# Cross-attention with the context standing in TensorE, softmax sums by VectorE tile adds

### What is the reference?

```python
# x: (16, 64, 256); context: (16, 1601, 256); 8 heads of 64
q = (x @ Wq).reshape(b, n, HEADS, DIM_HEAD).transpose(0, 2, 1, 3)
k = (context @ Wk).reshape(b, m, HEADS, DIM_HEAD).transpose(0, 2, 1, 3)
v = (context @ Wv).reshape(b, m, HEADS, DIM_HEAD).transpose(0, 2, 1, 3)
scores = jnp.einsum('bhnd,bhmd->bhnm', q, k) * scale
attn = jax.nn.softmax(scores, axis=-1)
out = jnp.einsum('bhnm,bhmd->bhnd', attn, v)
out = out.transpose(0, 2, 1, 3).reshape(b, n, HIDDEN)
return out @ Wo + bo
...
x = x + _L0_xattn_ref(_layernorm(x, axis=-1), ctx_1024, ...)
x = x + _L0_attn_ref(_layernorm(x, axis=-1), ...)   # self-attention over 64 rows
x = x + _L0_ffn_ref(_layernorm(x, axis=-1), ...)    # quantised feed-forward
```

### Which lines change?

In `pv` the context tile becomes the operand that stands in TensorE (the loaded weights) and the probabilities move through it in 512 columns: six products per tile instead of twelve, and an accumulator that has the 256 context features on the partitions in two banks. Even and odd batches use two banks each. The column of ones in the context is gone: VectorE adds the tiles of probabilities in a PSUM bank (`add_p`), ScalarE and VectorE split the result, and four products with a block of ones (`sums`) give the sums on the partitions of the heads. The accumulator isn't turned or normalised any more; the reciprocals of the sums are applied where the heads are taken out. The turned maxima, the sums and the head outputs go to the other batch's accumulator banks. In the last batch GpSimd takes all splits of the probabilities, where VectorE took every other one.

```diff
-        acc_n = prob[:, :, NT - 2:NT, :].rearrange("p a t q -> p a (t q)").rearrange("p a (j d) -> p a j d", j=NJ)
+        sum_hi, sum_lo = (t[:, :, KD - 1, :] for t in (acc_hi, acc_lo))
+        p_sum = move_ps
...
-                    if t < NT - 1 and (more_n or t % 2 == 1):
+                    if t < NT - 1:
                         split_p(b, par, t + 1)
...
+            def split_sum(b, par):
+                act.wait_ge(added, b * NA + NA)
+                act.activation(sum_hi[:, par, :], p_sum[:, :], ACT.Copy).then_inc(sum_hi_ok, 1)
+            def split_acc(b, par, k):
+                act.wait_ge(pv_ok, b * NT + NT)
+                if k == KD - 1:
+                    act.wait_ge(sums_ok, b + 1)
+                act.activation(acc_hi[:, par, k, :], acc_ps[2 * par + k][:, :], ACT.Copy).then_inc(acc_hi_ok, 1)
...
-            def normalise(b, par):
-                for j in range(NJ):
...
-                    dve.reciprocal(rinv[:, par, j:j + 1], acc_ps[j][:, D:D + 1]).then_inc(rinv_ok, 1)
...
+            def add_p(b, par, t):
+                n = cols(t)
+                dve.wait_ge(exp_ok, b * NT + (t + 1))
...
+                dve.tensor_tensor(p_sum[0:n, :], prob[0:n, par, 0, :] if t == 1 else p_sum[0:n, :], prob[0:n, par, t, :],
+                                  ALU.add).then_inc(added, 1)
+            def split_sum(b, par):
+                dve.wait_ge(sum_hi_ok, b + 1)
+                dve.tensor_tensor(sum_lo[:, par, :], p_sum[:, :], sum_hi[:, par, :].bitcast(F32), ALU.subtract
+                                  ).then_inc(sum_lo_ok, 1)
+            def invert(b, par, from_):
+                dve.wait_ge(sums_ok, b + 1)
+                dve.reciprocal(rinv[:, :, par, :], from_[:, 0:NJ * S].rearrange("p (j r) -> p j r", j=NJ)
+                               ).then_inc(rinv_ok, 1)
...
-                    dve.tensor_scalar(heads[rows, 2 * m:2 * m + 2, bass.ds(pair * 2 * S, 2 * S)]
+                    dve.tensor_tensor(heads[rows, 2 * m:2 * m + 2, bass.ds(pair * 2 * S, 2 * S)]
                                       .rearrange("p j (b q) -> p j b q", b=2),
-                                      from_[rows, :, :, h * S:(h + 1) * S], 1.0, None,
+                                      from_[rows, :, :, h * S:(h + 1) * S], rinv[rows, 2 * m:2 * m + 2, :, :],
                                       ALU.mult).then_inc(heads_ok, 1)
...
                     if t < NT - 3:
                         shift(b, par, t + 3)
                     elif more_n:
                         shift(b + 1, 1 - par, t + 3 - NT)
-                    if t in (1, 2) and not starts(b):
-                        split_acc(b - 1, 1 - par, t - 1, move_ps)
...
+                    if t in (1, 3) and not starts(b):
+                        split_acc(b - 1, 1 - par, t // 2)
+                    if t == 0 and not starts(b):
+                        split_sum(b - 1, 1 - par)
+                    if t == 3 and not starts(b):
+                        invert(b - 1, 1 - par, acc_ps[2 - 2 * par])
+                    if t < NT - 1:
+                        add_p(b, par, t + 1)
...
-                        if t % 2 == 0 and t < NT - 1:
-                            split_p(b, par, t + 1)
...
-                parts = ((pt_hi, cn_hi, DA), (pt_lo, cn_hi, DA), (pt_hi, cn_lo, D))
-                for j in range(NJ):
...
-                        last = pe.matmul(acc_ps[j][:, 0:w], p_t[0:n, h, j * P:(j + 1) * P], c_n[0:n, t, 0:w],
+                for k in range(KD):
+                    for i, (c_n, p_t) in enumerate(((cn_hi, pt_hi), (cn_hi, pt_lo), (cn_lo, pt_hi))):
+                        last = pe.matmul(acc_ps[2 * par + k][:, :], c_n[0:n, t, k * P:(k + 1) * P], p_t[0:n, h, :],
                                          start=(t == 0 and i == 0), stop=(t == NT - 1 and i == 2), skip_group_check=True)
...
-            def turn_acc(b, par, k, o):
...
+            def sums(b, par, o):
+                pe.wait_ge(sum_lo_ok, b + 1)
+                pe.wait_ge(sides_ok, 1)
+                for i, s in enumerate((sum_hi, sum_lo)):
+                    for h in range(2):
+                        last = pe.matmul(o[:, 0:NJ * S], sides[:, h * DH:h * DH + P],
+                                         s[:, par, :].rearrange("p (j h r) -> p h j r", j=NJ, h=2)[:, h],
+                                         start=(i == 0 and h == 0), stop=(i == 1 and h == 1), skip_group_check=True)
+                last.then_inc(sums_ok, 1)
```

More of the change, by code:

```diff
@@ L39, in perceiver_layer @@
     NG = len(GR)
-    DA = D + 2
     AH, AD = 16, D // 16
@@ L77, in perceiver_layer @@
         ct_lo = sb("ct_lo", [P, KD, MP], F32R)
-        cn_hi = sb("cn_hi", [P, NT, DA], F32R)
-        cn_lo = sb("cn_lo", [P, NT, DA], F32R)
+        cn_hi = sb("cn_hi", [P, NT, D], F32R)
+        cn_lo = sb("cn_lo", [P, NT, D], F32R)
         qp_hi = sb("qp_hi", [P, 2, KD, NQ], F32R)
@@ L92, in perceiver_layer @@
         row_top = sb("row_top", [P, NJ])
-        rinv = sb("rinv", [P, 2, NJ])
+        rinv = sb("rinv", [P, NJ, 2, S])
         stats = sb("stats", [P, RT, 6])
@@ L123, in perceiver_layer @@
         bias_k2 = sb("bias_k2", [P, KD, 2])
-        ones = sb("ones", [P, P])
+        sides = sb("sides", [P, 2 * P], F32R)
+        ones = sides[:, P:2 * P].bitcast(F32)
         w_abs = sb("w_abs", [P, 3, 2])
@@ L238, in perceiver_layer @@
         pt_lo_ok = sem("pt_lo_ok")
-        pt_lo_odd_ok = sem("pt_lo_odd_ok")
         pv_ok = sem("pv_ok")
-        acc_ok = sem("acc_ok")
+        added = sem("added")
+        sum_hi_ok = sem("sum_hi_ok")
+        sum_lo_ok = sem("sum_lo_ok")
+        sums_ok = sem("sums_ok")
         rinv_ok = sem("rinv_ok")
-        acc_n_act = sem("acc_n_act")
-        acc_n_dve = sem("acc_n_dve")
-        acc_turned = sem("acc_turned")
         acc_hi_ok = sem("acc_hi_ok")
@@ L270, in perceiver_layer @@
         masks_ok = sem("masks_ok")
+        sides_ok = sem("sides_ok")
         causal_ok = sem("causal_ok")
@@ L294, in starts, with more_than_one @@
             return isinstance(b, int) and b == 0
-        def last_batch(b):
-            return isinstance(b, int) and b == NB - 1
+        def more_than_one(b):
+            return not (isinstance(b, int) and b < 2)
         NF = 2 * KD
+        NA = NT - 1
         LEAD = 4
@@ L325, in perceiver_layer @@
         y_first = [ps[0], None, ps[1], None]
-        last_pair = [b[:, :].rearrange("p (j b r) -> p j b r", j=2, b=2) for b in acc_ps[2:4]]
-        move_pair = move_ps[:, :].rearrange("p (j b r) -> p j b r", j=2, b=2)
+        last_pair = [b[:, :].rearrange("p (j b r) -> p j b r", j=2, b=2) for b in acc_ps[0:2]]
+        loop_pair = [b[:, :].rearrange("p (j b r) -> p j b r", j=2, b=2) for b in (acc_ps[3], acc_ps[2])]
         block = ctx.enter_context(nc.Block())
@@ L420, in _ @@
             sp.wait_ge(pv_ok, (NB - 2) * NT + 4)
+            sp.wait_ge(added, (NB - 2) * NA + 3)
             load_ffn(0, "w_gate")
@@ L423, in _ @@
             sp.wait_ge(pv_ok, (NB - 2) * NT + 8)
+            sp.wait_ge(added, (NB - 2) * NA + 7)
             load_ffn(1, "w_up")
             batch(NB - 1, False, False)
-            sp.wait_ge(acc_turned, (NB - 1) * KD)
+            sp.wait_ge(sums_ok, NB - 1)
             load_ffn(2, "w_down")
@@ L441, in _ @@
             pool.memset(nhalf[:, :], -0.5).then_inc(pads_ok, 1)
-            pool.memset(cn_hi[:, :, D:D + 1].bitcast(F32), 1.0).then_inc(pads_ok, 1)
-            pool.memset(cn_hi[:, :, D + 1:DA].bitcast(F32), 0.0).then_inc(pads_ok, 1)
             pool.wait_ge(ident_ok, 1)
@@ L457, in split_n @@
                 pool.wait_ge(n_hi_ok, b * NG + g + 1)
-                pool.tensor_tensor(cn_lo[0:n, lo:hi, 0:D], raw_n[0:n, g % 2, 0:hi - lo, :],
-                                   cn_hi[0:n, lo:hi, 0:D].bitcast(F32), ALU.subtract).then_inc(n_lo_ok, 1)
+                pool.tensor_tensor(cn_lo[0:n, lo:hi, :], raw_n[0:n, g % 2, 0:hi - lo, :],
+                                   cn_hi[0:n, lo:hi, :].bitcast(F32), ALU.subtract).then_inc(n_lo_ok, 1)
             def split_p(b, par, t):
@@ L498, in _ @@
             pool.memset(own[:, :], 1.0).then_inc(masks_ok, 1)
-            pool.memset(ones[:, :], 1.0).then_inc(masks_ok, 1)
+            pool.memset(sides[:, :].bitcast(F32), 1.0).then_inc(masks_ok, 1)
             pool.wait_ge(masks_ok, 3)
+            pool.memset(sides[:, DH:P].bitcast(F32), 0.0).then_inc(sides_ok, 1)
             pool.affine_select(out=causal2[:, :, :], in_=causal2[:, :, :], compare_op=ALU.is_ge, fill=MASKED,
@@ L584, in split_n @@
                 act.wait_ge(ld_n[g % 2], (b * 2 + (g // 2 + 1)) * 16)
-                act.activation(cn_hi[0:n, lo:hi, 0:D], raw_n[0:n, g % 2, 0:hi - lo, :], ACT.Copy).then_inc(n_hi_ok, 1)
+                act.activation(cn_hi[0:n, lo:hi, :], raw_n[0:n, g % 2, 0:hi - lo, :], ACT.Copy).then_inc(n_hi_ok, 1)
             def take_scores(b, par, u, from_):
@@ L630, in batch @@
                 for t in range(NT):
-                    if t == 0 and not starts(b):
```

(105 more changed lines are left out.)

### Where does the old version spend its time?

One profiled execution on the slowest core, in us unless ns is written; L12 is line 12 of the kernel. 1 busy time (PEld: TensorE's weight loads), 2 busy tenths in 40 slices (PEclk: granted clock), 3 DMA queues, 4 the chain that ended last, 5 costly groups with the idle time before them and its releaser, 6 DMA issues.

```text
span 889.6 us, 16567 instructions
## 1 busy us (share of the span) xinstructions
PE 817.8 (92%) x5746; PEld 705.1 (79%) x5746; DVE 494.6 (56%) x913; ACT 594.4 (67%) x976; POOL 524.0 (59%) x373
## 2 busy tenths in 40 slices
PE   5899999999999999999999999999999787777875
PEld 2668888888888888888888888898888785675663
DVE  5335554654555555545554555556545785576653
ACT  3367777777777876777676767777776775546633
POOL 3267767667786868586667776777675761201100
PEclk9799999999999999999999999999999899999977
DMA  7122313222222223132303131313132210000000
GB/s 242 53 71 76 101 48 101 74 75 75 74 74 74 75 73 97 50 104 67 116 32 121 50 97 50 98 50 100 48 98 98 94 58 1 2 1 12 13 13 13
DMA packets 51233, 61.57 MB, mean 69 GB/s; under 512 B 6896, under 2 KB 37888, under 8 KB 51200
## 3 DMA queue, kind: packets, MB, share of 16 engines
q1 hardware_dynamic: 51200, 61.13, 22.6%
HBM read 60.07 MB, written 1.05 MB: 69 GB/s over the span
## 4 chain that ended last, share of the span: by engine, by line
PE 80%; DVE 11%; ACT 4%; issue 4%; POOL 2%; DMA 0%; DVEq 0%; POOLq 0%; ACTq 0%
PE low L1238 32%; PE high L1277 29%; PE low L1225 2%; PE low L1297 2%; PE high L1365 2%; PE high L1460 2%; PE low L1288 2%; DVE prob L852 1%; PE low L1405 1%; DVE nmax_a L1047 1%; PE low L1254 1%; PE low L1488 1%; PE low L1433 1%; POOL pt_lo L464 1%; PE high L1520 1%
## 5 line engine op out<-in xcount | busy, mean ns | idle before, releaser
L464 POOL TENSOR_TENSOR pt_lo<-prob,pt_hi 128x512 fp32r<-128x512 f32 (+1 forms) x202 | 263.0, 1302 | 185.6 <-ACT pt_hi L603 185.2
L1277 PE MATMUL high<-cn_hi,pt_hi 128*128 128x258 f32 (+1 forms) x832 | 243.0, 292 | 5.7 <-POOL pt_lo L464 2.4
L839 DVE TENSOR_TENSOR top<-low,top 128x512 f32<-128x512 f32 (+1 forms) x176 | 121.6, 691 | 208.5 <-ACT prob L591 208.2
L1277 PE MATMUL high<-cn_lo,pt_hi 128*128 128x256 f32 (+1 forms) x832 | 235.6, 283 | 0.0
L1277 PE MATMUL high<-cn_hi,pt_lo 128*128 128x258 f32 (+1 forms) x832 | 235.5, 283 | 0.0
L591 ACT ACTIVATE prob<-low 128x512 f32<-128x512 f32 x192 | 114.7, 597 | 144.8 <-PE low L1238 139.6
L1277 PEld LDWEIGHTS high<-cn_hi,pt_hi 128*128 128x128 f32 (+1 forms) x832 | 158.5, 191 | 17.9 <-issue 4.3
L1277 PEld LDWEIGHTS high<-cn_hi,pt_lo 128*128 128x128 f32 (+1 forms) x832 | 158.8, 191 | 4.7
L1277 PEld LDWEIGHTS high<-cn_lo,pt_hi 128*128 128x128 f32 (+1 forms) x832 | 158.9, 191 | 0.0
L852 DVE TENSOR_TENSOR prob<-prob,low 128x512 f32<-128x512 f32 (+1 forms) x208 | 140.6, 677 | 2.3 <-PE low L1254 2.3
L603 ACT ACTIVATE pt_hi<-prob 128x512 fp32r<-128x512 f32 (+1 forms) x208 | 131.6, 633 | 14.1 <-PE high L1277 5.3
(11 more groups left out here) (189 smaller groups left out, 997.0 us busy)
## 6 DMA issues: line engine op xcount, KB each, us to landing
raw_t<-in_ctx_t SPq DMA_DIRECT2D x48, 512.0 KB, 3.6
raw_n<-in_ctx_nat SPq DMA_DIRECT2D x48, 512.0 KB, 3.8
raw_t<-in_ctx_t SPq DMA_DIRECT2D x16, 65.0 KB, 1.9
raw_n<-in_ctx_nat SPq DMA_DIRECT2D x16, 65.0 KB
xs<-in_x SPq DMA_DIRECT2D x2, 512.0 KB, 3.9
prob<-in_w_gate SPq DMA_DIRECT2D x1, 1024.0 KB, 5.0
prob<-in_w_up SPq DMA_DIRECT2D x1, 1024.0 KB, 6.0
prob<-in_w_down SPq DMA_DIRECT2D x1, 1024.0 KB, 5.3
```

Of the source, the lines that this page charges most:

```text
L464: pool.tensor_tensor(pt_lo[0:n, at, :], prob[0:n, par, t, :], pt_hi[0:n, at, :].bitcast(F32), ALU.subtract).then_inc(pt_lo_ok, 1)
L839: dve.tensor_tensor(top[0:n, :], from_[0:n, :], prob[0:n, par, 0, :] if u == 1 else top[0:n, :], ALU.max).then_inc(bank_free, 1)
L1277: last = pe.matmul(acc_ps[j][:, 0:w], p_t[0:n, h, j * P:(j + 1) * P], c_n[0:n, t, 0:w], start=(t == 0 and i == 0), stop=(t == NT - 1 and i ...
```

### How long did it take before?

| | |
|---|---|
| median of three runs | 890.53 us |
| profiled execution, and its span | 891.34 us, 889.6 us |
| TensorE (PE) busy, matmuls | 817.8 us, 92% |
| VectorE (DVE) busy | 494.6 us, 56% |
| ScalarE (ACT) busy | 594.4 us, 67% |
| GpSimd (POOL) busy | 524.0 us, 59% |
| 370 to 625 us: PE, DVE, ACT, POOL busy | 251.53, 137.86, 186.40, 184.56 us of 255 |
| granted clock from 370 to 625 us | 1.00 of full |
| 730 to 780 us: PE, DVE busy | 35.73, 31.48 us of 50 |

### What did the forecast say?

TensorE was taken as the bound, busy 251.5 of 255 us of loop. From 890.5 us: 17 off for the batches, 5 for the last batch, 1 for the chain after, plus 1 for added waits, gives 868 us, range 858 to 880.

### Did it help?

Run time went up by 3.2%.

The kernel after takes 921.69 us, the median of four runs (917.82 to 922.73). Its ratio to the kernel before is 1.032, with a 95% interval from 1.027 to 1.037: slower by about 30 us.

A forecast was written before the change was run, and what follows sets the result against it.

The forecast's parts named there:

- 16 were forecast: Loop: 17 us saved over fifteen batches at net 1.15 us each, less 1 us charged for added waits.
- 5 shorter were forecast: Last batch: GpSimd takes all splits at about 1.3 us, off VectorE's queue, where VectorE's took 1.42; 5 us gained.
- 1 shorter was forecast: Chain after the last batch: it loses the normalisation, about 1 us gained.
- mostly into idle time: VectorE in the batches: twelve adds of 0.69 us, 8.3 us more per batch less 1.6 of normalisation, mostly fill idle time.
- 1 us for added waits: Whole kernel: the charge for waits caused by VectorE's new adds, 1 us.
- 74%: VectorE's busy share: to rise from 54% to about 74% with the adds.
- Main product, turns and sums: TensorE per batch: product gains about 0.45 us, accumulator turns 1.0, a wait some 0.2; sums cost 0.48; net 1.15 gained.
- The way to slower that was named: VectorE's queue: adds ahead of maxima and shifts make TensorE wait some 1.7 us per batch; 897 us; slower given 0.05.

### Why was the prediction wrong?

**The main cause.** The prediction of 868 us (858 to 880) missed, at 921.69 us, mostly because of one line that it passed over: the change moves the split of the next pair's queries on VectorE from step 6 to step 7 of the even batch. There it stands in the queue right ahead of the last maximum of the batch, and its second operation takes 2.75 us instead of 0.69 us, for GpSimd is in the middle of a 2.56 us split of the context. TensorE, which needs that maximum, is idle 2.84 us, once per pair of batches, and then runs at half the granted clock (1.2 of 2.4 GHz), for 6.8 us in five of the seven pairs. With that line alone put back, the kernel took 890.16 us; with that line alone changed in the kernel before, that kernel went from 892.58 to 912.69 us; with GpSimd's operation put out of the way and the line left, the kernel took 894.73 us.

That line makes 31.5 us of the 53.7 us between forecast and result (921.69 - 890.16 us). The other 22 us are gains that did not come: at 890.16 us the kernel without the stall is no more than 2.4 us faster than the kernel before and still above the forecast's range. In the traces its loop is 6.7 us shorter than before (16 were forecast), its last batch 4.1 us longer (5 shorter were forecast), and what follows 1.9 us longer (1 shorter was forecast).

**The step that failed: the new adds go "mostly into idle time", at "1 us for added waits".** For the adds themselves this held in the loop: with the adds cut to eight columns there (0.690 to 0.165 us each) a pair of batches still took 84.0 us. VectorE's busy share was forecast at 74% and is 73% with the split at step 6 (413.5 of 565 us), but partly by luck: 54% and the forecast's own 8.3 - 1.6 us in 42.5 make 70%, and the 1.75 us reciprocal per batch, which it left out, makes up the rest. What failed was to count VectorE's new work as busy time only, and not to look at what else changes place in its queue, and which instruction TensorE waits for. One late instruction cost 4.5 us per pair there, and twenty-four adds nothing.

A sign stood in the trace before. The forecast took VectorE's splits of the probabilities in the last batch at 1.42 us each, a mean of six: three of them took 0.68 us, and the longest 4.20 us, while GpSimd was at work on splits of its own.

**The size of the stall.** A pair takes 88.5 us with the split at step 7 and 84.0 us with it at step 6, 4.5 us more. The idle time before the turned maxima gives 2.84 - 0.19 = 2.65 us of it. The rest is the clock: the folding of the queries takes 2.75 us for 1.53 us and a tile's main product 2.86 us for about 1.40 us, 2.7 us together; some 1 us comes back, since a later wait of 1.01 us on a shift is hidden. In the kernel before with the split at step 7, a pair whose idle stretch was not followed by half clock took 87.6 us, and those with 6.8 us of it about 89.5 us. Seven pairs of 4.5 us would be 31.5 us, the difference of the two medians; that this fits so closely is in part chance, for between the first turned maxima and those of the last batch the two traces differ by 29.2 us (656.8 and 627.6 us).

**Main product, turns and sums: direction right, size half.** A main product takes 1.36 to 1.40 us for 1.43, as forecast, and the turns of the accumulator are gone. But four products for the sums take 0.75 us where 0.48 was taken, and TensorE waits up to 0.4 us ahead of them for a split of the accumulator. With the stall removed a pair gains 85.3 - 84.0 = 1.3 us; 2.3 us were forecast.

**The last batch: 5 us gained were forecast, 5 lost were measured.** From its turned maxima to its last product it takes 41.7 us, for 36.6 before, and 40.8 us with the split at step 6. The change gives all splits of the probabilities there to GpSimd, and the forecast counted them at about 1.3 us each, off VectorE's queue. TensorE's waits for these splits did not shrink: they are 4.5 us in the kernel after and were 3.8 us before (2.4 for GpSimd, 1.4 for VectorE). The chain of waits of the kernel after shows why: first GpSimd's queue, which now has all splits of the probabilities among those of weights and context, then VectorE's, in which the 1.75 us reciprocal and the adds stand among the shifts.

```profile
722.82 2.35 POOL ct_lo L471
725.17 1.68 POOL pt_lo L466
726.85 2.32 POOL cn_lo L460
729.17 1.24 POOL pt_lo L466
...
730.45 2.93 PE high L1276 x6
...
738.57 1.75 DVE rinv L874
740.32 0.59 DVE low L864
...
741.94 0.68 DVE prob L854
```

The shift at 741.94 us (L854) is the next after one at 734.62 us; ScalarE's exponentials wait for it. Later TensorE waits for a sum over weights of the feed-forward (`w_abs`), which stands in VectorE's queue among the adds; before, it didn't wait there:

```profile
753.76 0.39 PE L1342 MATMUL low<-w_abs,sides 128*128 128x6 f32 x2 [1.86 <-DVE w_abs L946]
```

In all, TensorE is idle 9.2 us of the last batch, for 5.8 before, and the half clock there lasts 10.2 us for 6.8. The forecast did not count that the adds, which come in place of VectorE's splits, take VectorE's time in the one batch where its queue ends the chain. With the adds cut to eight columns the wait for the weights is gone and the last batch is 2.2 us shorter; the share of the reciprocal and of GpSimd's queue was not run by itself and stays argued from the trace. What follows the last product was forecast 1 us shorter and got 2.2 us longer (161.8 to 164.0 us). The normalisation is gone, but two things are new in the chain: the reciprocal, and a small operation (`bias_k`) that takes 1.90 us where it took 0.24, beside a GpSimd split of weights from 756.10 to 758.50 us. The half clock there lasts 41 us for 35. How the 2.2 us divide among these was not run.

```profile
756.64 2.03 DVE bias_k L1195 x2
...
761.72 1.66 DVE rinv L874
```

**The way to slower that was named** had TensorE wait some 1.7 us per batch for late maxima, at 897 us, and had the adds as their cause. (1.7 us in sixteen batches on top of 868 make 895.) A late maximum was indeed what TensorE waited for, 2.84 us per pair; the adds were not its cause, and the clock was not in its price.

### What carries over to other kernels?

A change that moves one instruction in an engine's queue is priced by what stands behind it there and who waits for that, not by the engine's busy share. Before a VectorE operation with all its operands in SBUF is moved, look in the trace at what GpSimd runs at its new place, and read the single times behind a mean. And a single idle stretch of TensorE can be charged twice, once as idle time and once for the products behind it at half clock: here 2.65 and 1.9 us of 4.5.

### What did the runs show of the hardware?

**VectorE and GpSimd.** The same subtraction of 128 x 512 elements with both inputs in SBUF took 0.69 us with GpSimd idle, 2.75 us when it came 0.36 us behind the start of a GpSimd operation, and 2.57 us at 0.37 us behind one; each time it ended 0.55 us after that operation. The rounding ahead of it, with one input in SBUF, took 0.43, 0.91 or 1.52 us in the same way. The adds and maxima with an operand in PSUM stayed at 0.69 us beside a busy GpSimd. The first add of a batch, whose inputs are both in SBUF, took 0.98 to 1.10 us in the fourteen batches where it came 0.76 to 0.88 us behind the start of a GpSimd split, and again ended 0.55 us after it; in the first batch it started 0.03 us ahead of the split, and it took 0.69 us and the split 1.81 us instead of 1.29. The Trainium skill, on its page "SBUF — State Buffer", section "Who interferes with whom", states that a VectorE instruction with two SBUF inputs contends with a GpSimd instruction that reads SBUF, that a `tensor_scalar` in a two-port mode does too, and that whichever issues first holds the shared ports for the whole instruction; the trace agrees, with these numbers.

**The reciprocal.** A reciprocal of 128 x 256 elements from PSUM took 1.75 us; a multiplication of 64 x 256 elements took 0.42 us, and the reciprocals of one column before took 0.155 us. The forecast had no term for it. The Trainium skill, page "VectorE: DVE Perf Modes", section "First, the fixed hardware budget", says that the reciprocal is an iterative division with a repeat count of 8; the row shows the higher cost per element, but not that count.

**The clock.** In the loop of the kernel before, where no wait of TensorE is longer than 1 us, the granted clock is 1.00 throughout from 115 to 680 us. In the kernel after a stretch at 0.50, 3.4 to 13.7 us long and mostly 6.8, came after each of the seven idle stretches of 2.8 us. With the split at step 7 in the kernel before it came after five of the six idle stretches of 2.52 us. With GpSimd's split moved it came in every second pair, 3.4 us long, though TensorE was idle 0.78 us before the turned maxima in each pair. With the split at step 6 it came once between 115 and 680 us, 3.4 us long, where no wait of TensorE ahead was longer than 1.1 us. Idle time in the trace thus goes with the half clock, but does not by itself tell when it comes.
